# Three buffers for gathered and listed rows, and message parts split and stored a half step later

### Which function is being tuned?

```python
def layer0(x, src, dst):                       # 12,500 x 64
    h = x + segment_sum(x[src], dst)
    return relu(h @ W1 + b1) @ W2 + b2
def layer1(x, edge_attr, src, dst):
    m = gelu(concatenate([x[src], edge_attr]) @ W_msg + b_msg)
    return gelu(((1 + eps) * x + segment_sum(m, dst)) @ W_upd + b_upd)
x = layernorm(x + layer0(x, src, dst))
x = layernorm(x + layer1(x, edge_attr, src, dst))
```

### Which lines change?

`rows` and `list_rows` get three buffers in place of two, and their waits and semaphores count by three; `picked` moves into the region of `shared` that layer 1 uses for `msg`. In layer 0, `split_y` and the store of the parts move from the odd half step that makes `y` into the following even one; the store of `y` itself stays. Two semaphores of the `general` branch are shared with others. The diff, cut:

```diff
+ROWS_AHEAD = 3
-        rows = sb("rows", [P, SLOTS, GF])
-        picked = sb("picked", [P, SLOTS, GF])
-        list_rows = sb("list_rows", [P, SLOTS, 2, d3], BF16)
+        rows = sb("rows", [P, ROWS_AHEAD, GF])
+        picked = shared[:, 6 * GF:8 * GF].rearrange("p (h e) -> p h e", h=SLOTS)
+        list_rows = sb("list_rows", [P, ROWS_AHEAD, 2, d3], BF16)
...
+        def last_turn(j):
+
+            return node_turn(j // 2 - 1) if j % 2 == 0 else None
...
             def store_y_parts(s, j, n):
-                store_y(s, j, n)
                 sp.wait_ge(y_split_step, 5 * j + 5)
                 sp.dma_start(pair_rows(msg_parts, j, n), y_parts[:, 0:2 * n, :].rearrange("p (j q) f -> p j (q f)", q=2)
                              ).then_inc(s.stored, 16)
...
             for j in range(halves):
-                half_step(0, j, store_y_parts)
+                if last_turn(j):
+                    store_y_parts(N[0], last_turn(j)[0], last_turn(j)[2])
+                half_step(0, j, store_y)
+            store_y_parts(N[0], last_turn(halves)[0], last_turn(halves)[2])
+            store_y(N[0], in_loop, REST)
             store_y_parts(N[0], in_loop, REST)
...
                 s, c = L[n], p_of(g)
-                h = c % SLOTS
-                if c >= SLOTS:
+                h = c % ROWS_AHEAD
+                if c >= ROWS_AHEAD:
                     if n == 0:
-                        pool.wait_ge(s.summed, p_at(c - SLOTS) + 1)
+                        pool.wait_ge(s.summed, p_at(c - ROWS_AHEAD) + 1)
                     else:
-                        pool.wait_ge(pre_ready, c - SLOTS + 1)
+                        pool.wait_ge(pre_ready, c - ROWS_AHEAD + 1)
...
-                s, e = L[n], m % SLOTS
-                if m >= SLOTS:
-                    pool.wait_ge(s.picked, 2 * (m - SLOTS) + 2)
+                s, e = L[n], m % ROWS_AHEAD
+                if m >= ROWS_AHEAD:
+                    pool.wait_ge(s.picked, 2 * (m - ROWS_AHEAD) + 2)
...
                 make_onehot(0, g + 1)
+                if last_turn(j):
+                    split_y(N[0], last_turn(j)[0], last_turn(j)[2])
                 for c in (2 * j, 2 * j + 1):
...
                     add_bmsg(N[0], turn[0], turn[2])
-                    split_y(N[0], turn[0], turn[2])
...
             add_group(0, n_groups - 1)
+            split_y(N[0], last_turn(halves)[0], last_turn(halves)[2])
...
-                dve.wait_ge(L[1].gathered[h], 16 * GROUP * (c // SLOTS + 1))
+                dve.wait_ge(L[1].gathered[c % ROWS_AHEAD], 16 * GROUP * (c // ROWS_AHEAD + 1))
                 if c >= SLOTS:
                     dve.wait_ge(msg_ready, p_at(c - SLOTS) + 1)
-                nc.vector.tensor_tensor(pre[:, h, :], msg_ps, rows[:, h, :], ALU.add).then_inc(pre_ready, 1)
+                nc.vector.tensor_tensor(pre[:, h, :], msg_ps, rows[:, c % ROWS_AHEAD, :], ALU.add
+                                        ).then_inc(pre_ready, 1)
...
-                    pe.wait_ge(L[0].gathered[c % SLOTS], 16 * GROUP * (c // SLOTS + 1))
-                    sum_group(0, g, lambda k: rows[:, c % SLOTS, k * d:(k + 1) * d])
+                    pe.wait_ge(L[0].gathered[c % ROWS_AHEAD], 16 * GROUP * (c // ROWS_AHEAD + 1))
+                    sum_group(0, g, lambda k: rows[:, c % ROWS_AHEAD, k * d:(k + 1) * d])
...
-                    pe.wait_ge(s.listed[e], 32 * (m // SLOTS + 1))
+                    pe.wait_ge(s.listed[m % ROWS_AHEAD], 32 * (m // ROWS_AHEAD + 1))
```

More of the change, by code:

```diff
@@ L375, in edge_sems @@
             s.list_pick = sem(f"l{n}_list_onehots_made")
-            s.listed = sems(f"l{n}_list_rows_gathered")
+            s.listed = sems(f"l{n}_list_rows_gathered", ROWS_AHEAD)
             s.picked = sem(f"l{n}_halves_picked")
-            s.gathered = sems(f"l{n}_gathered")
+            s.gathered = sems(f"l{n}_gathered", ROWS_AHEAD)
             s.onehot_ready = sem(f"l{n}_onehot_ready")
@@ L390, in general_sems @@
             s = Names()
-            s.idx, s.key = sem(f"g{n}_idx"), sem(f"g{n}_key")
+            s.idx, s.key = ((L[1].list_away, L[1].list_pick), (L[1].hop, L[1].staged))[n]
             s.gathered = L[1].gathered[n]
@@ L1540, in pick_rows @@
                         last = nc.tensor.matmul(to, pick[:, b, RANKS, edges],
-                                                list_rows[:, e, hh % 2, k * d:(k + 1) * d],
+                                                list_rows[:, m % ROWS_AHEAD, hh % 2, k * d:(k + 1) * d],
                                                 start=False, stop=k == PARTS - 1, skip_group_check=True)
```

### Where does the old version spend its time?

How to read it: one execution, slowest core, us unless ns; L and a number is a source line. 1 busy time by engine, 2 the same in 40 slices (tenths; PEclk the granted TensorE clock), 3 DMA queues, 4 the chain that set the end, 5 groups by cost and what they waited for, 6 DMA issues and landing times.

```text
span 3086.1 us, 84116 instructions
## 1 busy us (share of the span) xinstructions
PE 2298.0 (74%) x31810; PEld 2061.5 (67%) x31810; DVE 2151.6 (70%) x4538; ACT 1503.8 (49%) x2925; POOL 2103.6 (68%) x2188
## 2 busy tenths in 40 slices
PE   3257777777777777777725688888888888888886
PEld 2146666666666666666624577877777777877876
DVE  7567899999889999986512366666666666666654
ACT  1023444444445444445311366666665666666654
POOL 4567777777767677777727766766676766667765
PEclk6567999999889999988756799999999999999998
DMA  3224545555445545555422476676766766667763
GB/s 102 94 73 104 124 125 123 125 123 130 120 118 128 127 120 128 123 124 141 85 91 56 109 161 156 160 165 154 164 160 155 166 153 161 158 156 164 167 149 80
DMA packets 714678, 402.70 MB, mean 130 GB/s; under 512 B 573425, under 2 KB 678589, under 8 KB 714030
## 3 DMA queue, kind: packets, MB, share of 16 engines
q1 hardware_dynamic: 644648, 319.56, 40.2%
q0 software_dynamic: 69632, 77.73, 13.5%
HBM read 263.09 MB, written 133.99 MB: 129 GB/s over the span
## 4 chain that ended last, share of the span: by engine, by line
PE 37%; DVE 30%; issue 12%; ACT 7%; POOL 7%; DMA 5%; DVEq 2%; SPq 0%; ACTq 0%; POOLq 0%
PE psum L1448 17%; DVE pick L1122 9%; POOL rows L651 6%; PE psum L1713 6%; DVE onehot L962 4%; DVE slot_pick L1109 3%; DVE in_list L1081 3%; PE psum L1493 3%; ACT stage L753 3%; ACT away L732 3%; PE psum L1536 2%; DMA shared<-in_edge_attr 2%; PE psum L1514 2%; DVE acc L976 2%; DVE ranks L1041 2%
## 5 line engine op out<-in xcount | busy, mean ns | idle before, releaser
L651 POOL DMA_INDIRECT rows<-in_x,src_idx x896 | 891.6, 995 | 342.7 <-issue 267.6
L651 POOL DMA_INDIRECT rows<-msg_table,src_idx x896 | 845.7, 944 | 329.2 <-issue 273.6
L753 ACT CAST stage<-psum 128x384 bf16<-128x384 f32 x1200 | 537.9, 479 | 649.0 <-PE psum L1493 639.8
L1493 PE MATMUL psum<-table,slot_pick 125*128 125x192 bf16 x2400 | 408.1, 253 | 284.1 <-ACT stage L753 149.3
L732 ACT ACTIVATE away<-psum,part 128x512 f32<-128x512 f32 x384 | 264.1, 688 | 601.7 <-DVE pick L1122 599.2
L1109 DVE TENSOR_SCALAR slot_pick<-psum,part_col 125x512 bf16<-125x512 f32 x600 | 446.1, 743 | 82.2 <-PE psum L1475 80.0
L976 DVE TENSOR_TENSOR acc<-acc,psum 64x48 f32 x832 | 164.9, 198 | 466.1 <-PE psum L1448 448.0
L1122 DVE TENSOR_TENSOR pick<-psum,part_col 100x1024 bf16<-100x1024 f32 x384 | 470.3, 1225 | 12.7 <-issue 0.5
L1536 PE MATMUL psum<-slots,pick 100*128 100x64 bf16 x9216 | 473.9, 194 | 5.7 <-issue 3.8
L1536 PEld LDWEIGHTS psum<-slots,pick 100*128 100x128 bf16 x9216 | 421.9, 99 | 10.9 <-issue 6.2
L1493 PEld LDWEIGHTS psum<-table,slot_pick 125*128 125x128 bf16 x2400 | 178.3, 100 | 341.8 <-DVE slot_pick L1109 241.7
(11 more groups left out here) (145 smaller groups left out, 3495.0 us busy)
## 6 DMA issues: line engine op xcount, KB each, us to landing
slot_rows<-stage SPq DMA_DIRECT2D x600, 192.0 KB
slots<-slot_rows SPq DMA_DIRECT2D x192, 600.0 KB
shared<-in_edge_attr SPq DMA_DIRECT2D x207, 256.0 KB
rows<-in_x,src_idx POOLq DMA_INDIRECT x896
rows<-msg_table,src_idx POOLq DMA_INDIRECT x896
x_parts<-table SPq DMA_DIRECT2D x1, 4687.5 KB
table<-msg_parts SPq DMA_DIRECT2D x1, 4687.5 KB
msg_parts<-shared SPq DMA_DIRECT2D x47, 96.0 KB
```

The lines of the kernel that those rows point to most:

```text
L651: pool.indirect_dma_start(out=rows[:, h, k * d:(k + 1) * d], out_offset=None, in_=from_table, in_offset=bass.IndirectOffsetOnAxis(ap=src_i ...
L753: nc.scalar.copy(stage[:, b, part * hop_f:(part + 1) * hop_f], hop_ps[n][at % 2]).then_inc(s.staged, 1)
L1493: last = nc.tensor.matmul(hop_ps[n][at % 2][:, i * d3:(i + 1) * d3], slot_pick[:, chunk % SLOTS, c * SLOT:(c + 1) * SLOT], table[:, chunk ...
```

### How fast was the old version?

| | us |
|---|---|
| median of 3 runs | 3092.62 (3088.71 to 3097.21) |
| profiled execution, its own time | 3087.93 |
| its span | 3086.1 |
| busy: TensorE matmul / weight load | 2298.0 / 2061.5 |
| busy: VectorE | 2151.6 |
| busy: GpSimd | 2103.6 |
| busy: ScalarE | 1503.8 |

### Faster or slower?

New time over old: 0.993, so faster.

The changed kernel takes 3074.11 us (median of 5 runs, 3062.80 to 3076.53) against 3092.62 us: a ratio of 0.993, 95% interval 0.9907 to 0.9953, so 18.5 us less by the medians. The profiled execution took 3074.11 us, with a span of 3072.3 us.

A forecast was written before the change was run, and what follows sets the result against it. It took VectorE to bound layer 0's main part, GpSimd its end and layer 1's prelude, and TensorE, ScalarE and VectorE handing on to each other in layer 1. 8 + 22 = 30 us off 3092.6 gave 3062.6, range 3,032 to 3,088 us.

The forecast's parts named there:

- The moved split was put at 0 us: Split of the message rows: moves VectorE work between neighbouring half steps without removing any, 0 us.
- The danger named: Even half step: SyncE waits for the split before slot transfers, half a microsecond net in 47 turns, about 3,115 us.
- The third buffers remove nearly all of GpSimd's waits: Both layers: nearly all GpSimd waits for a free list buffer go (122.4 us layer 1, 75.9 layer 0), no work added.
- GpSimd enters the end of layer 0 one half step further ahead: Layer 0 after the lists are prepared, where GpSimd sets the pace: up to 12 us won, 8 taken.
- Layer 1 wins 22 of the 35.4 us in which VectorE waits for rows: Layer 1: eight VectorE waits, 35.4 us; part returns as waits for TensorE's product, so 22 us won.
- The prelude of layer 1 stays bound by GpSimd's issue: Layer 1's prelude: GpSimd's issue still bounds it; no gain entered in the sum.

### Why the prediction came out right in its number and wrong in its steps

The prediction was 3,062 us, 30 us less, with 3,032 to 3,088 as the range; 3074.11 us lies in it, and 18.5 us less is the way that was forecast. That it lies there is luck in part, as it rests on two errors of opposite sign: the buffers were worth more than forecast, and a cost was put at nothing. The main cause of the outcome: three buffers make the kernel about 46 us faster (with them alone 3038.45 against 3084.28 us, by the ratio's interval 35 to 61), and the late split of the message rows gives 26 to 36 us of that back (ratio 0.9930 against 0.9845 is 26 us; traces of 3072.3 and 3040.1 us differ by 32 us; the late split alone, on the kernel before, costs 35.3 us).

- **The moved split was put at 0 us, as VectorE work that only moves between neighbouring half steps.** This is the step that failed, and the largest. It counted VectorE's work and not what ran beside it. Before, the split's five instructions ran while TensorE summed the group before, and the addition after them waited 0.34 us on average. In the changed kernel VectorE idled 1.48 us there (1.72 in the place looked at) and paid for the split later. The even half steps of layer 0 went from 11.86 to 12.92 us, 35.7 us in its main part. With the split put back they took 11.99 us. An even and an odd half step together took 27.41 us before and 28.40 changed; with the split put back 27.77, and with it left in the even half step but put in front of the addition, 27.85 us (the whole kernel 3053.00 us, against 3086.38 of the kernel before beside it). Along with the loss went TensorE's granted clock in that stretch, 0.91 before and 0.88 in both kernels with the late split; its share of the loss isn't separated. That VectorE was busy 471 of 520 us said it bounds the stage, so a place where its idle time can be filled is worth as much as work taken away.
- **The danger named: SyncE's wait for the late split holds up the slot rows and costs half a microsecond in each turn, about 3,115 us.** The size of the danger was near (about 0.9 us a turn, and 35.3 us with the late split alone), its cause was not. SyncE did wait, 214.9 us for the split between 300 and 1300 us (40.1 before), but in that time slot transfers ended a single wait of an engine, 1.0 us long. With only SyncE's store left late, and the split made early again, the kernel took 3039.32 us, as with neither moved.
- **The third buffers remove nearly all of GpSimd's waits.** Wrong. Its waits for a free list buffer were 96.5 us in layer 1 in place of 122.4, and 114.8 in layer 0 in place of 75.9; with the buffers alone 93.4 and 84.3. In layer 1 they were 93.4 us with two list buffers too. GpSimd can start its DMAs 1.25 us apart, 12.5 us for ten, and a half step takes about 13.6 us, so it fills the third buffer and waits again. What the buffer buys is the lead, once for each stretch in which GpSimd is the slower one.
- **GpSimd enters the end of layer 0 one half step further ahead: 8 us.** Right, a little small: 11.1 us in the changed kernel, 14.3 with the buffers alone. It is the listed rows' buffer that gives it: with three row buffers and two list buffers the stretch took 191.5 us, 179.8 with three of both.
- **Layer 1 wins 22 of the 35.4 us in which VectorE waits for rows.** Direction right, size too large: 14.7 us after the prelude (18.2 with the buffers alone). The eight waits vanished, but VectorE's waits for TensorE grew by 27 us (14.4 before the addition of sums, 12.8 before that of rows). Part of even this gain doesn't hang on those waits: with two list buffers they were back at 25.1 us and 15.8 us of the gain stayed. And with the late split alone, which changes nothing in layer 1, the stretch was already 9.0 us shorter than in the trace of the kernel before; measured from there the gain is 5.7 us (9.2 with the buffers alone).
- **The prelude of layer 1 stays bound by GpSimd's issue, and layer 0's prelude isn't mentioned.** Nothing was added for either, and they gave 24.7 us together. In layer 1 GpSimd had filled both buffers and stood for 29.5 us until VectorE had taken the first rows, which it could do only when the edge attributes were in; with the third buffer it stood 21.0 us, a group of DMAs further, and the prelude was 7.1 us shorter. In layer 0 it waited 61.8 us for TensorE's sums in the first 280 us, with the third buffer 32.7 us, and the prelude was 17.6 us shorter. A stage bound by an engine's rate still gains when that engine can start it with more done.

The Trainium skill ("PSUM — Partial Sum Buffer", section "Engine vs sequencer instructions") says that the queues of ScalarE, VectorE and GpSimd are strictly first in, first out. The traces agree: once VectorE stood at the addition of sums it stood for 1.72 us, with the whole split, 1.4 us long and ready, behind it in the queue.

GpSimd's numbers here are those of making the DMAs, not of moving rows. By the Trainium skill ("Perfetto Trace Analysis", section "DMA Instruction — SWDGE (GPSIMD)") the profile's end of such an instruction is the end of its descriptor generation. The trace agrees: in the kernel before, the last gather of a group near the end of layer 1 was on GpSimd from 2984.20 to 2985.14 us, and its rows landed 6.55 us after its start.

One thing stays open. All four kernels that have three row buffers and the split in a hidden place are 7.9 to 14.0 us slower in layer 0's main part than the kernel before (1097.1 to 1103.2 us against 1089.2), and it is mostly the odd half steps that are longer, by 0.2 to 0.4 us. In these four TensorE was busy 841.4 to 847.2 us there for what took 828.3 before, at a granted clock of 0.89 to 0.90 against 0.91. Between the two kernels with the late split it is the other way: the one with two buffers is the longer (1130.8 against 1124.9 us). Whether the longer lead of the gathers does this, the new place of `picked`, or the chance of the one trace of the kernel before, in which TensorE was busy the least of all in this stretch and the most of all in layer 1's main part, wasn't tried.

### What carries over to other kernels?

Before moving an instruction on the engine that bounds a stage, look at what it stands in front of: if the next one waits for another engine, the instruction is nearly free where it is and can cost most of its length elsewhere (here about 1 of 1.4 us), and a late one is best put just ahead of the next such wait. A further buffer behind a faster producer hardly shortens its waits (177.7 us for a free list buffer in place of 198.3 here); count its gain as one lead for each stretch in which the producer is the slower engine, preludes and ends above all. Lay the traces of before and after side by side by progress, not by time: a small total can hide 50 us won and 36 us lost. And look at a second trace of the kernel before, or at a stretch that the change doesn't touch, before believing a gain of less than 10 us in one stretch.

### What did the runs show of the hardware?

A gather by indirect DMA lands much later than it ends on GpSimd. The chain of waits of the kernel before, near its end and at the end of layer 0, puts the last gather of a group from its start to its landing (start us, us, what) at:

```profile
1508.33 5.28 DMA rows<-in_x,src_idx
```

```profile
2984.20 6.55 DMA rows<-msg_table,src_idx
...
3011.73 6.09 DMA rows<-msg_table,src_idx
```

For 128 rows of 256 bytes, about 0.94 us of it on GpSimd, that is 5.3 to 6.6 us. The Trainium skill ("DMA: Bandwidth & Descriptors", section "Anatomy of one DMA — SWDGE (gpsimd) path") has about 2.0 us of fixed cost for a DMA of this path; the measurement decides, and for these gathers, in stretches in which the core's DMAs moved 89 to 133 GB/s, it is about three times as long.
